# Softmax normalisation at the end of a query block: reciprocal after the broadcast, and later waits

## The diff under test

In each of the 32 block ends the order becomes: two ScalarE copies of the denominators (1x512 each) from PSUM into row 64 of `pt1`, the two broadcast matmuls of the denominators, two VectorE reciprocals of 64x512 from PSUM into `pt1`, and the two multiplications as before. Of the waits at the end of the block, that of TensorE for `at_b` moves to the first value matmuls of a block, which are emitted after the scores of group 1; those of ScalarE for `d_at` and `at_b` move to each exp. The tags `nr_a` and `nr_b` go to ScalarE's semaphore, `nc_a` and `nc_b` to VectorE's.

```diff
@@ emit_pv
             c.wait(te, "pt_fix", c.val("pt_fix"))
+            if kc0 == 0:
+                c.wait(te, "at_b", c.val("at_b"))
@@ in the loop over key groups
                 c.wait(sc, "nc_b", c.val("nc_b"))
+                c.wait(sc, "d_at", c.val("d_at"))
                 c.inc(sc.activation(ptb, ps[0:128, 0:2048], AF.Exp, bias=negc[:, 0:1]), "exp")
@@ end of a query block
-            c.wait(ve, "pv_g")
-            c.inc(ve.reciprocal(pt0[64:65, 0:512], ps[64:65, 4 * 512:4 * 512 + 512]), "nr_a")
-            c.inc(ve.reciprocal(pt0[64:65, 512:1024], ps[64:65, 5 * 512:5 * 512 + 512]), "nr_b")
+            c.wait(sc, "pv_g", c.val("pv_g"))
+            c.wait(sc, "nb_a", c.val("nb_a"))
+            c.wait(sc, "nb_b", c.val("nb_b"))
+            c.inc(sc.activation(pt1[64:65, 0:512],
+                                ps[64:65, 4 * 512:4 * 512 + 512], AF.Copy), "nr_a")
+            c.inc(sc.activation(pt1[64:65, 512:1024],
+                                ps[64:65, 5 * 512:5 * 512 + 512], AF.Copy), "nr_b")
             c.wait(te, "nr_a")
             c.wait(te, "nr_b")
             c.wait(te, "nc_b", c.val("nc_b"))
             c.inc(te.matmul(ps[0:64, 6 * 512:7 * 512], ones_row[64:65, 0:64],
-                            pt0[64:65, 0:512], start=True, stop=True), "nb_a")
+                            pt1[64:65, 0:512], start=True, stop=True), "nb_a")
             c.inc(te.matmul(ps[0:64, 7 * 512:8 * 512], ones_row[64:65, 0:64],
-                            pt0[64:65, 512:1024], start=True, stop=True), "nb_b")
-            c.wait(sc, "nb_a")
-            c.wait(sc, "nb_b")
-            c.wait(sc, "pv_g", c.val("pv_g"))
-            c.inc(sc.activation(pt1[0:64, 0:512], ps[0:64, 6 * 512:7 * 512], AF.Copy), "nc_a")
-            c.inc(sc.activation(pt1[0:64, 512:1024], ps[0:64, 7 * 512:8 * 512], AF.Copy), "nc_b")
+                            pt1[64:65, 512:1024], start=True, stop=True), "nb_b")
+            c.wait(ve, "nb_a")
+            c.wait(ve, "nb_b")
+            c.wait(ve, "at_b", c.val("at_b"))
+            c.inc(ve.reciprocal(pt1[0:64, 0:512], ps[0:64, 6 * 512:7 * 512]), "nc_a")
+            c.inc(ve.reciprocal(pt1[0:64, 512:1024], ps[0:64, 7 * 512:8 * 512]), "nc_b")
...
             drain_w(2)
-            c.wait(te, "at_b", c.val("at_b"))
-            c.wait(sc, "d_at", c.val("d_at"))
-            c.wait(sc, "at_b", c.val("at_b"))
```

More of the change, by code:

```diff
@@ L29 @@
              "q_h", "k_h", "c_s", "c_cp", "e2d", "exp",
-             "nc_a", "nc_b", "wo_h", "wv_h", "c_h", "h_hi", "h_sq",
+             "nr_a", "nr_b", "wo_h", "wv_h", "c_h", "h_hi", "h_sq",
              "rfb_c", "rhb_c", "ws_abs", "wt_abs", "w_tcp", "ln_sq",
@@ L39 @@
              "r_rf", "xn_t1", "xn_f", "xn_lo", "wq_l", "wk_l", "q_l",
-             "k_l", "q_sq", "k_sq", "r6a", "qn_m", "kn_m", "c_m", "c_n", "nr_a", "nr_b", "at_a",
+             "k_l", "q_sq", "k_sq", "r6a", "qn_m", "kn_m", "c_m", "c_n", "nc_a", "nc_b", "at_a",
              "at_b", "pt_fix", "vh_1", "wv_sp", "wo_sp", "c_sp", "wt_g",
```

## The program it belongs to

```python
xn = layernorm(x)                                  # x: 8 x 2048 x 1024
q, k, v = split(xn @ qkv_w.T + qkv_b)              # 16 heads of 64
logits = einsum('bhqd,bhkd->bhqk', q, k) / 8 - softplus(decay_alpha) * |i - j|
attn = softmax(logits, axis=-1)
out = einsum('bhqk,bhkd->bhqd', attn, v)
s = out @ out_w.T + out_b
g = silu(ternary_linear(gelu(ternary_linear(xn, w_up)), w_down))
x = x + s * g
```

## Baseline

| | before |
|---|---|
| time, median of 2 runs | 6095.79 us (6089.83 to 6101.74) |
| time of the profiled execution | 6001.49 us |
| its span, slowest core | 5999.8 us |
| granted TensorE clock, core medians of the two dies | 0.815, 0.816 |
| busy: TensorE, VectorE, ScalarE, GpSimd | 65%, 18%, 20%, 5% |
| chain of waits, share by engine | TensorE 59%, VectorE 12%, DMA 11%, ScalarE 10%, issue 7% |

### Profiler output for the unedited kernel

The page is one execution under the profiler, slowest core; times in us unless marked ns, Lnnn a source line. Parts: engine busy times, 40 slices in busy tenths (PEclk is TensorE's granted clock), DMA queues, the critical chain, the costliest instruction groups (busy, mean ns, idle before and its releaser), DMA issues.

```text
span 5999.8 us, 41564 instructions; the slowest of 8 cores (5976.5 to 5999.8 us)
## 1 busy us (share of the span) xinstructions
PE 3903.7 (65%) x14646; PEld 1266.2 (21%) x14646; DVE 1075.7 (18%) x1461; ACT 1187.0 (20%) x1425; POOL 309.7 (5%) x581
## 2 busy tenths in 40 slices
PE   4086775766756866757747757648466656656887
PEld 0032221212211221111211111113121212112333
DVE  2611112111111112221222211111111111110111
ACT  1100231321312213313313313200122222220000
POOL 0000000000000000000000000000111111110000
PEclk8588887777877878878878878779788888887989
DMA  1000110110110001101101101011200000004222
GB/s 56 14 14 11 30 39 20 37 37 22 37 30 16 4 14 46 49 20 47 51 18 50 45 24 32 25 59 47 89 31 28 32 28 31 28 31 148 101 100 100
DMA packets 85730, 246.29 MB, mean 41 GB/s; under 512 B 16990, under 2 KB 17022, under 8 KB 83606
## 3 DMA queue, kind: packets, MB, share of 16 engines
q1 hardware_dynamic: 56886, 167.82, 8.9%
q0 software_dynamic: 28640, 75.82, 3.7%
HBM read 167.79 MB, written 75.50 MB: 41 GB/s over the span
## 4 chain that ended last, share of the span: by engine, by line
PE 59%; DVE 12%; DMA 11%; ACT 10%; issue 7%; ACTq 0%; DVEq 0%; POOLq 0%; SPq 0%; POOL 0%
PE ps L743 12%; PE ps L940 5%; PE ps L942 5%; PE ps L1031 4%; PE ps L1033 4%; PE ps L713 3%; PE ps L732 3%; ACT pt L771 3%; PE ps L965 2%; DMA attn_scr<-pt 2%; PE ps L528 2%; PE ps L530 2%; PE ps L715 2%; PE ps L714 2%; PE ps L532 2%
## 5 line engine op out<-in xcount | busy, mean ns | idle before, releaser
L743 PE MATMUL ps<-pt,v_hat 128*65 128x512 f32 x2048 | 989.7, 629 | 23.3 <-DVE wtout L499 12.0
L771 ACT ACTIVATE pt<-ps,negc 128x2048 f32<-128x2048 f32 x256 | 503.6, 1967 | 917.1 <-PE ps L732 786.8
L1031 PE MATMUL ps<-h_ahi,wt_dn 128*128 128x512 bf16 x1024 | 393.3, 384 | 136.2 <-DMA h_alo<-h_scr_lo 136.2
L940 PE MATMUL ps<-xn_hi,wt_up 128*128 128x512 bf16 x1024 | 458.2, 447 | 27.9 <-DMA wt_up<-wup_t_scr 24.9
L942 PE MATMUL ps<-xn_lo,wt_up 128*128 128x512 bf16 x1024 | 455.2, 445 | 0.0
L713 PE MATMUL ps<-q_hi,k_hi 64*128 64x512 bf16 x1024 | 229.0, 441 | 313.0 <-ACT wsgn L490 137.0
L743 PEld LDWEIGHTS ps<-pt,v_hat 128*65 128x65 f32 x2048 | 276.1, 145 | 594.7 <-issue 594.7
L965 PE MATMUL ps<-h2b,ones_row 128*1 128x512 f32 x256 | 134.8, 608 | 401.1 <-ACT h2b L962 401.1
L1033 PE MATMUL ps<-h_alo,wt_dn 128*128 128x512 bf16 x1024 | 393.1, 384 | 0.0
L951 ACT ACTIVATE hful<-hpre 128x512 f32<-128x512 f32 x128 | 80.5, 629 | 820.0 <-DVE hpre L947 819.9
L715 PE MATMUL ps<-q_hi,k_lo 64*128 64x512 bf16 x1024 | 231.0, 443 | 0.0
(11 more groups left out here) (216 smaller groups left out, 3888.2 us busy)
## 6 DMA issues: line engine op xcount, KB each, us to landing
wstg<-wup_in SPq DMA_DIRECT2D x128, 256.0 KB, 2.6
wstg<-wdn_in SPq DMA_DIRECT2D x128, 256.0 KB, 2.7
h_scr_hi<-hhi POOLq DMA_DIRECT2D x128, 128.0 KB, 2.0
h_scr_lo<-hlo POOLq DMA_DIRECT2D x128, 128.0 KB, 2.0
h_ahi<-h_scr_hi SPq DMA_DIRECT2D x4, 4096.0 KB
h_alo<-h_scr_lo SPq DMA_DIRECT2D x4, 4096.0 KB
attn_scr<-pt POOLq DMA_DIRECT2D x64, 128.0 KB, 2.2
wup_t_scr<-wtout POOLq DMA_DIRECT2D x64, 128.0 KB, 2.0
```

What stands on the lines that cost most here:

```text
L743: c.inc(te.matmul(ps[0:65, b * 512:(b + 1) * 512], vrr[:, kc, h, 0:65], ptb[:, pcol:pcol + 512], start=(kc == 0), stop=(kc == KC - 1)), "p ...
L771: c.inc(sc.activation(ptb, ps[0:128, 0:2048], AF.Exp, bias=negc[:, 0:1]), "exp")
L940: c.inc(te.matmul(ps[0:128, b * 512:(b + 1) * 512], wt, xh, start=(dc == 0), stop=False), "up_mm0")
L1031: c.inc(te.matmul(ps[0:128, b * 512:(b + 1) * 512], wt, hh, start=(hc == 0), stop=False), "dn_mm0")
```

## Forecast, written ahead of the run

It took the serial block end, 19.4 us to an exp waiting for the stores' landing, as the bound; 58 us saved, perhaps 10 more, less 16, sum about 50 us off 6095.8, so 6045 us, range 5980 to 6105.

## Measured

New time over old: 0.9893, so faster.

The kernel takes 5994.09 us (median of 27 runs) against 6066.97 us of the kernel before (26 runs): 0.9893 of the time, 95% interval 0.9856 to 0.9931. In the profiled executions the span of the slowest core goes from 5999.8 to 5946.3 us, by 53.5 us. Both medians include executions in which one die ran at a lower clock; the ratio leaves these out.

What follows compares the result with a forecast made beforehand.

Steps and rivals of the forecast that it cites:

- a faster broadcast: At each block end, the broadcast behind the copies alone takes about 1.8 us instead of 3.65, saving 58 us over 32.
- blocks that the stores do not hold: A few block ends whose next exp does not wait for the stores may give 10 us more.
- a longer slow stretch: TensorE idles longer before the next scores, so the slow stretch behind the exp may grow half a microsecond per block, 16 us.
- The exp after a block end waits for the landing of the two stores, so earlier scores are worth nothing.: At block ends the exp waits for the stores' landing, so scores computed under the reciprocals gain nothing in most blocks.
- The scores cannot start early where a ScalarE weight piece is emitted: Where `drain_w` emitted a ScalarE piece, it waits for the multiplications and TensorE's wait on ScalarE's count covers it; no size.
- The reciprocals cost the same on 64 rows as on one.: At block ends, the 6.6 us of reciprocals stay on the path, unchanged for 64x512 as elements per partition are the same.
- the strongest way to the slower side: Slow stretch behind the exp grows 3 us per block at half clock, about 6134 us; slower by over 2% had chance 0.03.

## Review

### Why the prediction was right, and where its terms were off

It forecast a gain of about 50 us, 0.8%, nearly all of it from a faster broadcast (58 us), with 10 us more from blocks that the stores do not hold and 16 us lost to a longer slow stretch, and next to no gain from the overlap that the moved waits seem to open. The time fell to 0.9893 (0.9856 to 0.9931), 53.5 us between the profiled spans.

The main cause of the measured outcome is TensorE's clock under the two broadcast matmuls. Before, they followed two reciprocals, some 7.1 us of TensorE idle, ran at 1.2 GHz and took 3.64 us in every block. Moved ahead of the reciprocals, they follow two short ScalarE copies, 1.63 us of idle in most blocks, and take 2.16 us on average, 1.90 where the clock stays full. The median records of the two matmuls fell from 1067 and 1056 ns to 609 and 587. Over the 24 block ends inside pairs the broadcasts took 87.4 us before and 53.6 after; these 33.8 us and 7.9 us from the order of ScalarE's waits (0.33 us each) make up 41.7 of the 43.5 us by which those block ends shrank. (The 0.33 us is read in one block end; no run moved ScalarE's waits alone.) With the new order alone the kernel took 0.9909 of the time; with the old order and 24 unused matmuls under the reciprocals, which only keep the clock up, 0.9912; with the moved waits alone 0.9971, where 1 is inside the interval.

Step by step:

- *The exp after a block end waits for the landing of the two stores, so earlier scores are worth nothing.* Right. After the change the exps behind all 24 block ends inside pairs wait for the DMA, and with the scores moved ahead (by emitting the weight pieces later) these block ends were shorter by at most 7 us of 604. With a buffer of its own for the stored block the wait went away and the block ends shrank by 51.8 us; with both, by 136.5. The stores take 2.23 to 2.25 us each, one after the other, as GpSimd waits for the landing of the first before it issues the second. The Trainium skill, "DMA: Bandwidth & Descriptors", section "Anatomy of one DMA — SWDGE (gpsimd) path", gives such a DMA a fixed cost of about 2.0 us and little for its bytes; the traces agree, with 2.23 to 2.25 us for 128 KB.
- *The scores cannot start early where a ScalarE weight piece is emitted, since TensorE's wait on ScalarE's count covers it.* Right. In a block end after the change TensorE sat idle for 9.22 us until that piece was done, although its own wait for the multiplications had gone. With a buffer of its own for the stored block, the block ends of the fourth pair, which have no piece, fell from between 24.1 and 24.3 us to between 18.4 and 18.8, and those of the first pair, which have one, stayed at 23.9 to 25.4.
- *The reciprocals cost the same on 64 rows as on one.* Right: 3350 ns on 64 rows, 3355 on one.
- *The broadcast would take 1.8 us, saving 1.8 us in each of 32 block ends, 58 us.* The cause was right, and the size was off. Even at the full clock the broadcast takes 1.90 us, which it did in 19 of 32 blocks; in the other 13 the clock was low for part of it, and it took 2.17 to 3.26 us. The mean of 2.16 us saves 1.48 us in a block and 47 us in 32. The forecast had the full clock in every block.
- *A few blocks not held by the stores may give 10 us.* About the right number for mostly the wrong reason, so luck. The moved waits gave 12.0 us of block ends alone, and 7.6 on top of the new order. Most of it comes in every block end: the wait for the stores is now the last before the exp, and six fulfilled waits no longer stand behind it, 0.33 us each time, 8 us in 24.
- *The longer idle would lengthen the slow stretch behind the exp by 16 us.* Wrong. TensorE was idle for 9.22 us before the scores instead of 4.06 (the line below, before the change), and those scores were all at 0.50, but the first two exp intervals of the 32 blocks took 472.3 to 478.2 us together on the eight cores after the change and 476.9 to 484.2 before. The scores of the first group are hidden behind the stores anyway, and in both kernels TensorE ran the scores after the next exp at 0.50 in the block read. So the strongest way to the slower side, 3 us more per block, did not come either.

```profile
781.64 0.61 PE L713 MATMUL ps<-q_hi,k_hi 64*128 64x512 bf16 x2 [4.06 <-DVE wsum L472]
```

The sum came out close in part by luck: the broadcast saved 11 us less than forecast, and the loss of 16 us did not come.

The stage from the first to the last exp shrank by 52.7 us: 43.5 in the block ends inside pairs, 7.6 in the seven intervals between pairs (1077.6 to 1070.0), 1.6 inside the blocks. That is the whole of the span's 53.5 but 0.8.

Open: why the intervals between pairs shrank by 7.6 us (9.6 by the mean of the eight cores), where the broadcasts in them took 11.8 us less. Each is some 150 us long and holds two projections, and no run isolated them.

### What to carry to other kernels

A short matmul in a serial tail costs what the clock makes it cost. Put it directly behind dense matmuls, and the long VectorE operation behind it, when that operation costs the same on more rows; but count on the full clock in most blocks only, here 19 of 32. Before counting on an overlap that a removed wait should open, read which wait ends last at the next step and what else the remaining waits cover: here two holds ended 0.67 us apart in the block read, so that removing one gave little, and a semaphore shared by tags turned a wait for an exp into one for a weight piece. Where an engine waits for several things, put the one that comes last at the end of the list.

### What the runs showed of the hardware

A fulfilled wait of ScalarE is not free: in the chain before the change, seven waits follow each other at 0.05 to 0.06 us each, and with six fewer of them between the stores' landing and the exp, the exp came 0.33 us sooner.

A short idle does not always keep the clock. After the change 28 of the 32 broadcasts of the slowest core follow 1.63 us of idle, and among these are the fastest and the slowest, 1.90 us at clock 1.00 and 3.26 us at 0.56, so the length of the idle alone does not decide. In the kernel with 24 unused matmuls added under the reciprocals, core 0, these end at 772.59 at clock 1.00 and the broadcast starts at 774.34, after 1.75 us of idle; yet in this block it ran at 0.55 and took 3.4 us. The windows of the added matmuls and of the broadcast:

```profile
767.30:772.60 5.30, 5.29 (x25) 2.20 (x23) 5.08 (x2) 0.00 (x0) 0.00 (x0) 1.00 0.00 0
774.30:777.70 3.40, 3.36 (x4) 0.64 (x4) 0.00 (x0) 0.00 (x0) 0.00 (x0) 0.55 0.00 0
```

In 20 of the 32 blocks of the same core it took 1.89 to 1.91 us, in the other 12 it took 2.00 to 3.37. What sets these blocks apart was not tried.
